# Row stores and row loads of a selective scan, cut along another axis

## The edit

The stores go by groups of 32 channels (four for each tensor, each for all four blocks) instead of by blocks of 128 channels. Each load of 128 partitions becomes four loads of 32 partitions, one for each copy, and the waits count four completions instead of one.

```diff
-                                act.wait_ge(sig(f"dt_loaded{ct % 2}"), 16 * (ct // 2 + 1))
+                                act.wait_ge(sig(f"dt_loaded{ct % 2}"), 64 * (ct // 2 + 1))
...
-                                dve.wait_ge(sig(f"dx_loaded{ct % 2}"), 16 * (ct // 2 + 1))
+                                dve.wait_ge(sig(f"dx_loaded{ct % 2}"), 64 * (ct // 2 + 1))
...
                         for v, d, n in ((dtR, dtd, "dt"), (dxR, dxd, "dx")):
-                            sp.dma_start(v[ct % 2], d[:, ct, :, :, :].to_broadcast([4, 32, 4, T]))\
-                                .then_inc(sig(f"{n}_loaded{ct % 2}"), 16)
+                            for q in range(NP):
+                                sp.dma_start(v[ct % 2][32 * q:32 * q + 32, :, :], d[0, ct, :, :, :])\
+                                    .then_inc(sig(f"{n}_loaded{ct % 2}"), 16)
...
                             for v, d, n in ((dtF, dtd, "dt"), (cvF, dxd, "dx")):
                                 sp.wait_ge(sig(n + "_ready"), 1)
-                                for ct in range(JI):
-                                    sp.dma_start(d[0, ct, :, :, :].rearrange("d g t -> g d t"), v[:, ct, :])\
-                                        .then_inc(sig("rows_stored"), 16)
-                            sp.wait_ge(sig("rows_stored"), 2 * JI * 16)
+                                for g in range(4):
+                                    sp.dma_start(d[0, :, :, g, :].rearrange("c d t -> d c t"),
+                                                 v[32 * g:32 * g + 32, :, :]).then_inc(sig("rows_stored"), 16)
+                            sp.wait_ge(sig("rows_stored"), 8 * 16)
```

## What the kernel has to compute

```python
xc = _silu(xc + conv_b[None, :, None])                      # after a depthwise convolution
dt = jax.nn.softplus(jnp.einsum('btr,ir->bti', dt_lo, dt_proj_w) + dt_proj_b)
...
def step(h, inp):
    dt_t, B_t, C_t, x_t = inp
    dA = jnp.exp(dt_t[..., None] * A[None])
    dBx = dt_t[..., None] * B_t[:, None, :] * x_t[..., None]
    h = dA * h + dBx
    y_t = jnp.sum(h * C_t[:, None, :], axis=-1)
    return (h, y_t)
```

## Baseline

| | |
|---|---|
| time, median of 3 | 6766.2 us (6753.66 to 6767.86) |
| the profiled execution | 6768.47 us; its span 6766.8 us |
| busy: TensorE, VectorE, ScalarE | 5308.8, 4721.1, 3918.8 us |
| share of the span | 78%, 70%, 58% |
| DMA | 318.28 MB, mean 47 GB/s |

### One profiled run, no edit

One profiled execution on the slowest core, in us unless ns is written; L12 is line 12 of the kernel. 1 busy time (PEld: TensorE's weight loads), 2 busy tenths in 40 slices (PEclk: granted clock), 3 DMA queues, 4 the chain that ended last, 5 costly groups with the idle time before them and its releaser, 6 DMA issues. The chain is left out here.

```text
span 6766.8 us, 106263 instructions
## 1 busy us (share of the span) xinstructions
PE 5308.8 (78%) x40130; PEld 3631.9 (54%) x40130; DVE 4721.1 (70%) x7338; ACT 3918.8 (58%) x9287; POOL 301.6 (4%) x239
## 2 busy tenths in 40 slices
PE   5688787877778877878877878877878787788866
PEld 3455555555555555555555555555555555555544
DVE  2666678676677676677676777666786766777765
ACT  3456555656556565556565656565566565566553
POOL 0000000000000000000000000000000000000000
PEclk8688888898888898888898888898888888888977
DMA  1111111111111111111111111111111111111110
GB/s 62 54 48 46 50 41 45 54 47 48 48 40 48 56 45 51 43 41 52 55 45 45 44 45 52 49 46 50 41 46 54 48 48 48 39 49 56 45 49 12
DMA packets 132076, 318.28 MB, mean 47 GB/s; under 512 B 12576, under 2 KB 80312, under 8 KB 123216
## 3 DMA queue, kind: packets, MB, share of 16 engines
q1 hardware_dynamic: 131536, 310.76, 14.0%
HBM read 267.69 MB, written 42.99 MB: 46 GB/s over the span
## 5 line engine op out<-in xcount | busy, mean ns | idle before, releaser
L1318 DVE TENSOR_TENSOR_SCAN second<-second 128x1024 f32<-128x1024 f32 x512 | 1153.6, 2279 | 21.3 <-ACT second L995 17.7
L995 ACT ACTIVATE second<-second,anew 128x255 f32<-128x255 f32 x2048 | 855.9, 509 | 191.5 <-DMA second<-dt_rows 191.1
L1311 DVE TENSOR_TENSOR second<-second 128x1024 f32<-128x1024 f32 x512 | 611.2, 1214 | 430.5 <-DMA second<-dx_rows 423.9
L1323 DVE TENSOR_TENSOR second<-second 128x1024 f32<-128x1024 f32 x512 | 633.9, 1263 | 0.1
L635 PE MATMUL ybank<-second,sumi 128*32 128x256 f32 x4096 | 373.1, 441 | 282.8 <-DVE second L1323 274.9
L1024 ACT ACTIVATE third<-bank,xnm 128x256 f32<-128x256 f32 x1024 | 396.7, 482 | 169.8 <-DVE xnm L1367 165.0
L868 ACT ACTIVATE first<-bank,nmx 128x256 f32<-128x256 f32 x512 | 246.9, 482 | 337.1 <-DVE nmx L1155 331.2
L1292 DVE SCALAR_TENSOR_TENSOR second<-second,convw 128x256 f32<-128x256 f32 x384 | 160.6, 481 | 396.4 <-ACT second L829 394.2
L397 PE MATMUL bank<-ident,x 128*128 128x128 f32 x640 | 125.0, 342 | 369.7 <-issue 223.4
L1367 DVE TENSOR_REDUCE xnm<-bank 128x4 f32<-128x1024 f32 x256 | 309.0, 1218 | 66.1 <-PE bank L669 66.1
L1482 POOL TENSOR_TENSOR x<-x,pbr 128x512 f32<-128x512 f32 x32 | 100.0, 3124 | 5147.5 <-DVE x L1135 5147.5
(11 more groups left out here) (291 smaller groups left out, 11944.9 us busy)
## 6 DMA issues: line engine op xcount, KB each, us to landing
second<-dt_rows SPq DMA_DIRECT2D x128, 512.0 KB
second<-dx_rows SPq DMA_DIRECT2D x128, 512.0 KB
first<-in_wproj SPq DMA_DIRECT2D x32, 1024.0 KB, 4.9
first<-in_wcols SPq DMA_DIRECT2D x32, 1024.0 KB, 4.9
second<-bc_rows SPq DMA_DIRECT2D x256, 128.0 KB, 3.0
dt_rows<-second SPq DMA_DIRECT2D x128, 128.0 KB
dx_rows<-second SPq DMA_DIRECT2D x128, 128.0 KB
x<-in_x SPq DMA_DIRECT2D x33, 256.0 KB, 2.8
```

What stands on the lines that cost most here:

```text
L995: last = A(dA[u % 2][:, g, 1:T], dtR[ct % 2][:, g, 1:T], ACT.Exp, scale=anew[:, 4 * ct + g, ng:ng + 1])
L1311: TTn(hs[u % 2], dxR[ct % 2], brep[:, ng, :].unsqueeze(1).to_broadcast([P, 4, T]), ALU.mult).then_inc(sig("dBx_ready"), 1)
L1318: dve.tensor_tensor_scan(flat, dA[u % 2].rearrange("p g t -> p (g t)"), flat, 0.0, ALU.mult, ALU.add).then_inc(sig("scanned"), 1)
L1323: TTn(hs[u % 2], hs[u % 2], crep[:, u % NP, :].unsqueeze(1).to_broadcast([P, 4, T]), ALU.mult).then_inc(sig("hc_ready"), 1)
```

## Timing with the edit

The edit saved 5.0% of the run time.

The changed kernel takes 6422.75 us (median of 4, 6419.02 to 6430.3) against 6766.88 us before (median of 4). The ratio is 0.9497, 95% interval 0.9481 to 0.9514: 344 us, or 10.75 us a batch on the average of 32. In the middle of the traces, from one batch's load of B and C rows to the next, it is 204.8 us before (not 203) and 194.5 after. The profiled execution took 6421.47 us, its span is 6419.8 us. Busy times over the span: TensorE 5246.9 us (82%), VectorE 4731.7 us (74%), ScalarE 3912.1 us (61%).

A forecast was written before the change was run, and what follows sets the result against it. The prediction took the kernel to be bound, where the change acts, by a transfer on about 4 of 16 DMA engines. Keeping 11 of 13.2 us a batch, 32 x 11 = 352 us, 6766 - 352 = about 6410 us, range 6320 to 6510.

The forecast's parts named there:

- The wait as the price: In each of 32 batches VectorE's first multiply waits 13.2 us for the dt-times-x rows; nearly all of it goes.
- Why 4 engines: Storing and reloading rows runs at DMA share 0.24, about 4 of 16 engines, the length of the outermost dimension.
- When the rows land: Stores take about 7 us; the first eight loads land by about 3072 instead of 3085, VectorE ready about 3072.5.
- What is not kept: Of VectorE's 13.2 us wait a batch 11 are kept, as its scans then wait for ScalarE.
- the wait for ScalarE: VectorE's scans wait for ScalarE, free about 2 us later and needing 4 x 0.51 us for each step.
- The two small terms: TensorE, at clock 0.84, may return a little more; 24 more issues a batch cost SyncE about 12 us, unwaited for.
- the case against: Parts of 32 partitions don't spread over more engines; added issues delay the first load about 2 us: 6830 us; slower 0.02.

## Review

### Why the prediction was right, and what it missed in size

The main cause of the gain: the stores and the loads of the dt rows and the dt-times-x rows had 4 as the outermost dimension of their access pattern and ran on 4 of the 16 DMA engines. With 32 outermost they run on 16, and VectorE's wait for the first rows of each batch shrinks from 423.9 us to 10.2 us over the kernel. The time fell by 344 us, from 6766.88 to 6422.75 us; 6410 us had been forecast, from 6320 to 6510.

**The wait as the price.** The prediction put the cost of the old transfers at VectorE's wait, 13.2 us in each of 32 batches. Four kernels, in which only the stores, only the loads or the cut of the loads differ from the change, bear it out. The wait of 423.9 us was profiled where the kernel before took 6767 us; the first four rows were measured on a chip where it took 6737 us and was not profiled, so their comparison may be off by some of these 30 us:

| kernel | wait of the multiply for its rows, us | less than 423.9 by | time less than before by |
|---|---|---|---|
| stores alone changed | 175.5 | 248.4 | 250 |
| loads alone changed | 186.1 | 237.8 | 238 |
| loads in four parts, 4 outermost, stores changed | 191.3 | 232.6 | 244 |
| loads in two parts, 2 outermost, stores changed (one run) | 502.7 | -78.8 | -85 |
| the change | 10.2 | 413.7 | 344 |

While much of the wait is left, the time follows it nearly one to one. Only in the whole change, where it is nearly gone, does the time gain less.

**Why 4 engines.** The prediction took a DMA share of 0.24 for 4 of 16 engines, and the outermost dimension for the reason. The runs agree. With the stores alone changed, still eight transfers of 128 KB in pieces of 1 KB but with 32 outermost and not 4, the share went from 0.24 to 0.73. With loads cut in four, but with 4 copies outermost in each, it stayed at 0.25; cut in two, with 2 outermost, it fell to 0.13. A broadcast by itself is not the reason: the B and C rows are loaded as broadcasts too, with 32 copies outermost, and had a share of 0.61 in the kernel before. The stores changed also in the number of partitions that each reads (128 before, 32 after), which no run varies alone; among the loads, though, 4 outermost with 128 partitions, 2 with 64 and 32 with 32 gave shares of 0.24, 0.13 and 0.89, which follow the outermost dimension and not the partitions.

The Trainium skill, page "DMA: Bandwidth & Descriptors", section "Why a DMA increments its semaphore by 16 and not by 1", states that a DMA takes the largest number of engines up to 16 that divides the slowest dimension, sizes of 1 apart, of both access patterns, and that each engine used posts its own count to the semaphore. The traces agree: the packets under 512 B grew from 12,576 to 31,008, by 576 a batch, which is 40 DMAs on 16 engines less 16 DMAs on 4, one packet for each engine used. With the stores changed, 15,648 for loads with 2 outermost and 18,720 for loads in four parts with 4 outermost fit the same count, with 2 and 4 engines for each load. Its section "Rules for kernel authors" states that an outermost dimension of a size c under 16, such as a leading broadcast of c copies, confines a DMA to at most c engines. Here the shares were 0.24 at 4 copies and 0.13 at 2, near 4/16 and 2/16.

**When the rows land.** The forecast was that stores would take about 7 us from their issue and the first rows for VectorE would land just as it came free. The forecast was a little too slow. The stores took 5.7 us at 184 GB/s, where the rate of the B and C rows, 157 GB/s, had been assumed. The first load went out 12.5 us after the B and C rows instead of 20.6. A part of the dt-times-x rows took 3.2 us from issue to landing (the median), so by an estimate from the issue times the rows were there some 3 us before VectorE asked. VectorE did not wait for them in that batch, so the earlier landing was worth nothing there.

**What is not kept.** Of the 13.2 us the prediction kept 11, since the scans would then wait for ScalarE's exponentials; 10.75 were measured. The timeline of VectorE after (start us, us, line, and the wait in brackets) shows the wait that takes over:

```profile
2913.12 2.35 DVE L1311 TENSOR_TENSOR second<-second 128x1024 f32<-128x1024 f32 x2
2916.91 4.57 DVE L1318 TENSOR_TENSOR_SCAN second<-second 128x1024 f32<-128x1024 f32 x2 [1.43 <-ACT second L995]
```

and the same place before:

```profile
3085.24 2.36 DVE L1311 TENSOR_TENSOR second<-second 128x1024 f32<-128x1024 f32 x2 [12.69 <-DMA second<-dx_rows]
3087.52 4.47 DVE L1318 TENSOR_TENSOR_SCAN second<-second 128x1024 f32<-128x1024 f32 x2
```

In the groups of the whole span, idle time before the multiply fell by 413.4 us (430.5 to 17.1), that before the scans rose by 41.6 us (21.3 to 62.9) and that before the reduction behind TensorE's scores (L1367) by 15.6 us (66.1 to 81.7); VectorE's busy time rose by 10.6 us (4721.1 to 4731.7). 413.4 - 41.6 - 15.6 - 10.6 is 345.6, and the span fell by 347.0 us; all other idle times of VectorE together changed by the 1.4 us between the two. The mechanism was named rightly but its share was too large: about 2 us a batch had been given to the wait for ScalarE, and it measured 41.6 / 32 = 1.3. The waits for TensorE (0.5 us a batch), VectorE's longer busy time (0.3) and the idle time that stayed before the multiply (0.3 of the 13.2) were not foreseen; what lengthened the first two is not shown. They happened to make up for the 0.9 us by which the wait for ScalarE had been taken too high, so it is luck that the sum came within 13 us.

**The two small terms, and the case against.** A little more was hoped for from TensorE. In the stretch of the wait before, its granted clock averaged 0.84 of 2.4 GHz: it was busy 2.57 of the 5 us from 3075 us at a clock of 0.97, and from 3080 to 3085 us the clock was 0.50, the lower level of 1.2 GHz. In the same stretch after, the mean was 0.93. Over the span TensorE was busy 61.9 us less (5308.8 to 5246.9), but VectorE's wait for its scores grew by 15.6 us, so no gain beyond the wait is to be seen in the sum above. The added issues on SyncE, some 0.4 us each, cost nothing that the traces show. The case against, that parts of 32 partitions would not spread and their issues would delay the first load (6830 us), failed at its first step: the shares rose to 0.70 and 0.89.

### What to carry to other kernels

A DMA share that sits near 4/16 while an engine waits was here a question of shape and not of bandwidth: look at the outermost dimension of both access patterns, a leading broadcast of a few copies above all, and write each copy as a DMA of its own with many partitions outermost. Cutting a transfer in parts was worth nothing by itself: four parts with 4 outermost gained nothing, two parts with 2 outermost lost. Price such a change by the wait of the engine that asks first, and then ask which engine becomes ready next: the new loads alone gained 238 us and the new stores alone 250, but both together 344 and not 488, because there were only 424 us of wait to take, and as it ran out other waits, and to a small part longer work of VectorE, took back some 70 of them.

### What the runs showed of the hardware

Issuing a load can hold up SyncE when earlier loads are still under way on few engines. In the kernel after, issuing four loads of 128 KB on 16 engines took 1.7 to 1.8 us. With the loads in four parts on 4 engines, the first four loads of the batch traced took 2.21 us to issue and the next ones 5.63 to 6.31 us for each four. With the loads in two parts on 2 engines it rose from 1.06 to 15.84 us for a pair:

```profile
2880.66 1.06 SPq L1589 DMA_DIRECT2D second<-dt_rows  x2
2881.76 3.25 SPq L1589 DMA_DIRECT2D second<-dx_rows  x2
2885.05 7.57 SPq L1589 DMA_DIRECT2D second<-dt_rows  x2
2892.66 15.84 SPq L1589 DMA_DIRECT2D second<-dx_rows  x2
```

The loads of one run have the same shape, so the long issues are not the cost of their descriptors; that a queue was full is the likely reading, but no run shows it. Busy engines alone do not do it: in the kernel before, four loads of 512 KB on 4 engines were issued one right behind the other in 0.51 to 0.62 us each. And an issue was no dearer for a wider spread: 0.42 to 0.45 us for a part of 128 KB on 16 engines, about 0.51 us for a load of 512 KB on 4.
